# Window attention: another order of the copies and statistics ahead of the first image

## The diff under test

The diff below is whole but for blank lines and unchanged lines around.

- On TensorE, the wait for the one-hot copies of the values moves from before `query_tables` to after the first boundary.
- On ScalarE, the copy of one head's query rows into `work` becomes a function, `work_rows`, which in the opening is called between the queries and after the keys; in later boundaries it stays where it was. The six one-hot copies and the square root for images 1 to 3 move into the first boundary, between the value copies.
- On VectorE, `bn_stats` of image 1 is issued in pairs of tiles between the keys' rests; those of images 2 and 3 and all the aggregation stay behind the last rest. The bias is added after `split_tokens`; the reciprocal for images 1 to 3 moves behind the first boundary.

```diff
@@ -2270,9 +2270,10 @@
             keys_part(0, 0, 5)
             pe.wait_ge(s_w, 16 * 3)
             pe.wait_ge(s_oz, 1)
-            pe.wait_ge(s_og, 1)
             query_tables(0, 0)
             boundary(None, (0, 0))
+            pe.wait_ge(s_og, 1)
             with pe.Fori(0, B - 1) as i:
                 turn(i, False)
             turn(B - 1, True)
@@ -2312,6 +2313,12 @@
                 pr, a = n // 2, n % 2
                 nc.scalar.activation(pairs[:, pr, a * HALF:(a + 1) * HALF], psM[:, a, a:a + HALF], ACT.Copy
                                      ).then_inc(sg["pairs_ready"], 1)
+            def work_rows(i, half, x):
+                waiter(act, i)("pairs_ready", half * 6 + 2 * (x // 2) + 2)
+                nc.scalar.activation(work[0:64, x, 0:L], pairs[64 * (x % 2):64 * (x % 2) + 64, x // 2, :], ACT.Copy
+                                     ).then_inc(sg["work_ready"], 1)
             def fill(i, half, x, last_batch):
@@ -2346,10 +2353,9 @@
                 i, half = new
                 wait = waiter(act, i)
-                wait("pairs_ready", half * 6 + 6)
-                for x in range(HG):
-                    nc.scalar.activation(work[0:64, x, 0:L], pairs[64 * (x % 2):64 * (x % 2) + 64, x // 2, :], ACT.Copy
-                                         ).then_inc(sg["work_ready"], 1)
+                if old is not None:
+                    for x in range(HG):
+                        work_rows(i, half, x)
                 relative_rows(act, wait, half, 0, lambda o, x: nc.scalar.activation(o, x, ACT.Copy),
                               "table_rows_act")
                 wait("table_rows_act", (half + 1) * NTS)
@@ -2357,6 +2363,9 @@
                 wait("work_ready", half * HG + HG)
                 if old is not None:
                     waiter(act, old[0])("out_divided", old[1] * NPR + NPR)
+                else:
+                    act.wait_ge(s_sum3, 3)
                 for x in range(HG):
                     nc.scalar.activation(qhi[0:ONE, x, :], work[0:ONE, x, 0:L], ACT.Copy
                                          ).then_inc(sg["qhi_ready"], 1)
@@ -2364,6 +2373,14 @@
                     nc.scalar.activation(vhi[:, x, :, 0:64],
                                          psS[1][0:P, x % 2, 0:HG * HD].rearrange("p (h d) -> p h d", d=HD),
                                          ACT.Copy).then_inc(sg["vhi_ready"], 1)
+                    if old is None and x in (1, 2, 3):
+                        for hh in (2 * x - 2, 2 * x - 1):
+                            last = nc.scalar.activation(vhi[:, :, hh, 64:128], ohT, ACT.Copy)
+                        if x == 3:
+                            last.then_inc(s_og, 1)
+                    if old is None and x == 4:
+                        act.wait_ge(s_ln, 2)
+                        nc.scalar.activation(rstd[:, CH:NT], rstd[:, CH:NT], ACT.Sqrt).then_inc(s_sd, 1)
             def words(i, half, last_batch):
@@ -2448,15 +2465,11 @@
                 keys_part(0, 0, n)
             for n in range(6):
                 queries_part(0, 0, n)
+                if n:
+                    work_rows(0, 0, n - 1)
             keys_part(0, 0, 4)
             keys_part(0, 0, 5)
-            act.wait_ge(s_ln, 2)
-            nc.scalar.activation(rstd[:, CH:NT], rstd[:, CH:NT], ACT.Sqrt).then_inc(s_sd, 1)
-            act.wait_ge(s_sum3, 3)
-            for hh in range(HG):
-                last = nc.scalar.activation(vhi[:, :, hh, 64:128], ohT, ACT.Copy)
-            last.then_inc(s_og, 1)
+            work_rows(0, 0, HG - 1)
             boundary(None, (0, 0))
             with act.Fori(0, B - 1) as i:
                 turn(i, False)
@@ -2478,10 +2491,12 @@
                         link(last)
                 last.then_inc(s_sum if b == 0 else s_sum3, 1)
+            def moments(t0, t1):
+                for t in range(t0, t1):
+                    v.bn_stats(st[:, t, :], h[:, t, :]).then_inc(s_v, 1)
+                link.n += t1 - t0
             def statistics(b0, b1):
-                for t in range(b0 * CH, b1 * CH):
-                    v.bn_stats(st[:, t, :], h[:, t, :]).then_inc(s_v, 1)
-                link.n += (b1 - b0) * CH
                 dve.wait_ge(s_v, link.n)
                 for t in range(b0 * CH, b1 * CH):
                     v.bn_aggr(mv_[:, t, :], st[:, t, :]).then_inc(s_v, 1)
@@ -2496,6 +2511,7 @@
             combine(0)
             dve.wait_ge(s_sum, 1)
+            moments(0, CH)
             statistics(0, 1)
             roots(0, 1, 1)
             dve.wait_ge(s_bpw, 16)
@@ -2726,22 +2742,25 @@
             for c in range(CH):
                 normalise(0, c)
-            add_bias(0)
             for g in range(3):
                 split_tokens(0, g)
+            add_bias(0)
             combine(1)
+            dve.wait_ge(s_sum3, 1)
             for n in range(4):
                 keys_part(0, 0, n)
+                if n < 3:
+                    moments(CH + 2 * n, CH + 2 * n + 2)
             combine(2)
             combine(3)
             keys_part(0, 0, 4)
             keys_part(0, 0, 5)
             dve.wait_ge(s_sum3, 3)
+            moments(2 * CH, NT)
             statistics(1, B)
-            dve.wait_ge(s_og, 1)
             dve.wait_ge(s_oz, 1)
+            boundary(None, (0, 0))
             roots(1, B, 2)
-            boundary(None, (0, 0))
             with dve.Fori(0, B - 1) as i:
                 turn(i, False)
             turn(B - 1, True)
```

## The computation

```python
# x: (4, 750, 192) after the layer norm; 12 heads of 64
q, k, v = heads(x @ wq), heads(x @ wk), heads(x @ wv)
attn = einsum('bhid,bhjd->bhij', q, k) * scale
attn = attn + einsum('bhid,ijd->bhij', q, rpk) * scale   # rpk: rows of two tables
attn = softmax(attn)
out = einsum('bhij,bhjd->bhid', attn, v) + einsum('bhij,ijd->bhid', attn, rpv)
return merge_heads(out) @ wproj + bproj
```

## Baseline

| | |
|---|---|
| median of 3 runs | 1778.48 us (1774.12 to 1779.3) |
| profiled execution | 1779.27 us, its span 1777.5 us |
| busy in the span: TensorE, VectorE, ScalarE, GpSimd | 87%, 67%, 56%, 19% |
| granted TensorE clock, mean of the span | 0.915 |
| granted TensorE clock, 431 to 437 us | 0.50 (TensorE idle) |
| granted TensorE clock, 449 to 460 us | 1.00 |
| first exponential of the attention starts | 461.76 us |

### Its profile

How to read it: one execution, slowest core, us unless ns; L and a number is a source line. 1 busy time by engine, 2 the same in 40 slices (tenths; PEclk the granted TensorE clock), 3 DMA queues, 4 the chain that set the end, 5 groups by cost and what they waited for, 6 DMA issues and landing times. The chain is left out here.

```text
span 1777.5 us, 32284 instructions
## 1 busy us (share of the span) xinstructions
PE 1545.6 (87%) x10815; PEld 1432.0 (81%) x10816; DVE 1198.3 (67%) x2259; ACT 990.7 (56%) x1818; POOL 343.4 (19%) x507
## 2 busy tenths in 40 slices
PE   4873899945999999899999899899999999646997
PEld 4762899944899899898899899799999889526996
DVE  3878555547785786785787686687777587485553
ACT  6433222224777578577577678577668657262221
POOL 4130566650100110110010010010010000103443
PEclk6886899976998999999899999999999899757999
DMA  8203111145101101100110110110110100191121
GB/s 257 68 23 95 45 56 57 58 118 141 43 11 37 43 11 37 45 11 18 29 43 10 30 44 19 28 43 19 29 43 19 28 8 19 45 311 46 59 61 30
DMA packets 61940, 94.86 MB, mean 53 GB/s; under 512 B 15645, under 2 KB 46512, under 8 KB 61423
## 3 DMA queue, kind: packets, MB, share of 16 engines
q1 hardware_dynamic: 52606, 72.92, 13.9%
q0 software_dynamic: 9200, 20.21, 3.9%
HBM read 72.58 MB, written 21.06 MB: 53 GB/s over the span
## 5 line engine op out<-in xcount | busy, mean ns | idle before, releaser
L2690 DVE TENSOR_TENSOR a_Plo<-a_PT,a_Phi 125x756 fp32r<-125x756 f32 x288 | 281.9, 979 | 72.5 <-ACT a_PT L2415 71.5
L2415 ACT ACTIVATE a_Phi<-a_S 125x756 fp32r<-125x756 f32 x288 | 231.2, 803 | 152.0 <-PE a_O L2209 128.4
L2580 DVE TENSOR_REDUCE a_nmx<-a_M 125x1 f32<-125x752 f32 x248 | 232.7, 938 | 102.9 <-PE a_M L2084 101.9
L1904 POOL TENSOR_TENSOR a_qlo<-a_work,a_qhi 127x750 fp32r<-127x750 f32 x48 | 79.2, 1659 | 1012.6 <-PE a_S L2190 510.9
L2415 ACT ACTIVATE a_PT<-a_S 125x756 f32<-125x756 f32 x288 | 230.3, 800 | 0.0
L1129 PE MATMUL m_psG<-m_w,m_xT 128*128 x788 | 167.3, 351 | 5.1 <-issue 2.3
L2190 PE MATMUL a_S<-a_qhi,a_khi 128*125 128x378 f32 x576 | 153.5, 348 | 10.0 <-DVE a_nmx L2580 6.8
L2202 PE MATMUL a_O<-a_Phi,a_vhi 125*128 125x378 f32 x576 | 150.3, 342 | 1.4 <-issue 1.1
L2209 PE MATMUL a_O<-a_Plo,a_vhi 125*128 125x378 f32 x576 | 147.5, 337 | 0.4 <-DVE a_Plo L2690 0.2
L2190 PE MATMUL a_S<-a_qhi,a_klo 128*125 128x378 f32 x576 | 147.6, 338 | 0.0
L2190 PE MATMUL a_S<-a_qlo,a_khi 128*125 128x378 f32 x576 | 147.0, 336 | 0.0
(11 more groups left out here) (431 smaller groups left out, 3017.1 us busy)
## 6 DMA issues: line engine op xcount, KB each, us to landing
a_qhi<-a_rdens SPq DMA_DIRECT2D x48, 187.5 KB, 3.3
m_w<-in_m_w SPq DMA_DIRECT2D x16, 384.0 KB, 7.2
a_wkv<-a_w4k SPq DMA_DIRECT2D x8, 768.0 KB, 4.9
a_wq<-a_w4q SPq DMA_DIRECT2D x8, 768.0 KB, 6.3
a_wkv<-a_w4v SPq DMA_DIRECT2D x8, 768.0 KB, 5.9
m_w<-in_m_w SPq DMA_DIRECT2D x8, 576.0 KB
m_X<-m_xn SPq DMA_DIRECT2D x8, 504.0 KB
m_w<-in_m_w SPq DMA_DIRECT2D x16, 192.0 KB, 7.5
```

What stands on the lines that cost most here:

```text
L1904: pool.tensor_tensor(qlo[0:ONE, u % HG % QLO, :], work[0:ONE, u % HG, 0:L], qhi[0:ONE, u % HG, :].bitcast(F32), ALU.subtract).then_inc(sg[ ...
L2415: last = nc.scalar.activation(to[:, wd % 2, :].rearrange("p (a l) -> p a l", a=2), psS[wd % 2][0:P, :, 0:HP], ACT.Exp, scale=SCALE)
L2580: v.tensor_reduce(nmx[:, u % 2, c:c + 1], bank[0:P, :, 0:376], AX.XY, ALU.max, negate=True).then_inc(sg["max_ready"], 1)
L2690: v.tensor_tensor(Plo[:, wd % 2, :], PT[:, wd % 2, :], Phi[:, wd % 2, :].bitcast(F32), ALU.subtract).then_inc(sg["exp_rest"], 1)
```

## Timing with the edit

The kernel needs nearly the same time, 0.31% less.

The changed kernel takes 1769.96 us (median of 20 runs, 1761.73 to 1777.86), the kernel before 1775.98 us (20 runs, 1766.43 to 1779.69). The ratio of the two is 0.9969, 95% interval 0.9955 to 0.9982: 5.5 us less, between 3.2 and 8.0 (by the ratio; the two medians differ by 6.0). The gain is clear; whether it is above 0.3% is not, since the interval reaches across that bound.

A forecast was written before the change was run, and what follows sets the result against it. A chain across engines was taken to bound one opening of about 60 us, with VectorE pacing it after the change; 8.7 us gained less 1 us for the clock gives about 7.7 us, so 1770.8 us, range 1766 to 1775.5.

The forecast's parts named there:

- the main mechanism: Opening: table products and ScalarE's tables no longer wait for one-hot and query copies; VectorE then sets the pace.
- The slow case of the forecast: Boundary: clock stays at 1.2 GHz, TensorE's 9.07 us about double, copies add 2.3; 11.4 us loss against 8.7 gain, 1781 us.
- the gain behind the key rests: Opening, after the last key rest: VectorE's table copies end near 439.8, where tables were complete at 448.53; 8.7 us gained.
- the loss to the clock: Opening: TensorE still pauses for VectorE's table copies, so part may be granted 1.2 GHz; 1 us taken off.
- the loss to the query copies: Opening: query copies and pairs of moments between keys may delay keys and rests by some tenths; nothing taken off.

## Looking back

### Why the prediction came out as it did

The forecast was 1770.8 us, a gain of 7.7; measured were 1769.96 us and a gain of 5.5 us (3.2 to 8.0). The direction and the main mechanism held; one cost was taken too small. That the time itself came out within 0.8 us is in part luck: it was counted from 1778.48 us, the median of three runs, while twenty runs put the kernel before at 1775.98, and these 2.5 us covered a gain that was 2.2 us smaller than forecast.

**What makes the gain.** Before, TensorE could not start the position-table products of the first image until ScalarE had copied one-hot rows into the value buffer, and ScalarE could not do that until VectorE had finished the statistics of three images: TensorE stood for 13.25 us. The forecast said that the table products would no longer wait for this chain. With the one-hot copies alone put back ahead of the products, the opening grew by 4.94 of the 6.47 us that it had lost, TensorE stood for 10.46 us, and the kernel took 0.9993 of the time before (0.9977 to 1.0009). Taking that wait away is the main cause of the gain.

**What sets the pace then.** The forecast said VectorE, through the statistics that it does ahead of its table copies, and put the stretch from the late statistics to the first rounded query row at 8.7 us less. It shrank from 20.58 to 12.04 us, 8.54 less. Issuing the twelve late statistics three times added 6.33 us of work and moved the table copies by 6.24 us, which shows VectorE as the pacer. Moving six of the eighteen statistics between the key rests was taken as 1.6 us saved; with them put back the table copies came 1.55 us later, and between the rests they cost nothing.

**The step that missed.** "Query copies and pairs of moments between keys may delay keys and rests by some tenths" (moments are the `bn_stats` instructions), and the sum took nothing off for it. For the statistics it held; for the query copies the delay was 1.4 us in the changed kernel, and 1.0 to 1.4 over the four traces that have these copies. They stand on ScalarE between the queries, and TensorE's next products wait for ScalarE to empty the accumulator; so the last two pairs of keys are rounded later, and VectorE waits 1.42 us for them, at the very place that now paces the opening. With the query copies put back behind the keys this wait is gone, and the span from the first query product to the last key rests falls from 11.08 to 9.70 us, at a mean granted clock of 0.77 and 0.76; before the change it was 9.60 us, at 1.00. There the 5 us of copies fit beside VectorE's statistics and hold up nothing. So this part of the change buys nothing once the one-hot wait is gone and costs 1.0 to 1.4 us. This is read from one trace of each kernel; the run times do not resolve it (1771.64 us, median of ten runs, with the copies back behind the keys).

**The clock.** The forecast took off 1 us because TensorE would still pause for VectorE's table copies and part of the stretch might run at 1.2 GHz. The boundary, from the first rounded query row to the first exponential, took 13.70 us against 13.23, 0.47 more. TensorE had paused 3.45 us; the granted clock then averaged 0.78 from 431 to 437 us and 0.57 from 437 to 441 us, with TensorE busy throughout the latter, and from 441 us it was 1.00. The Trainium skill, "TensorE: Matmul & The Clock Gate", Part 1, says that the array falls to 1.2 GHz after idling and returns after sustained work; the trace agrees in kind, with the numbers just given. That the low clock reached into the boundary does not follow from the pause alone: with the query copies put back behind the keys TensorE paused the same 3.45 us, the clock averaged 0.71 during the table products that follow, and the boundary ran at 1.00 in 13.24 us. What decides this is open. The slow case of the forecast, half clock through the whole boundary, did not come.

**The sum.** 8.54 gained, 1.48 lost between the first query product and the last rests, 0.47 lost in the boundary and 0.12 ahead of the first key rest leave 6.47 us, which lies inside the measured interval of 3.2 to 8.0. Of the terms in the forecast's sum, the gain behind the key rests was nearly right (8.7 against 8.54), the loss to the clock was set too high (1 against 0.47), and the loss to the query copies stood at nothing. The other 5.7 us by which the two profiled spans differ lie outside this stretch: 3.3 us in unchanged code, whose cause no run shows, 1.4 us of an earlier DMA landing, the rest behind the opening. Whether the DMA landing is touched by the change is open: from the first addition for image 0 to that for image 1, which waits for it, it was 19.80 us in the one trace of before, and 17.81 to 18.81 in four traces with the changed code up to there.

**No new table load.** The square root moved into the boundary, between copies and ahead of the exponentials. The Trainium skill, "ScalarE: Activation LUTs", section "Table sets: the hidden batching unit", says that cheap functions such as copies are in every set, while the square root and the exponential anchor different ones. The trace agrees: there are three loads of 1283 ns at the exponentials' line before and after, and none beside the moved root.

### What to carry to other kernels

Look at what a wait protects and put it in front of the first reader: the one-hot rows were needed only by the value products, not by the table products, and one misplaced wait tied three engines into a chain. When such a chain is cut, ask at once which engine paces next, and test it by adding known work there. Filling an engine's gaps is free only if nobody waits for what comes next on it: statistics between VectorE's rests cost nothing, copies between the instructions with which ScalarE empties TensorE's accumulators cost 1.0 to 1.4 us.

### What the runs showed of the hardware

- One kernel's executions spread by more than this change is worth. In the rounds of the experiments the kernel before took between 1770.25 us at a mean clock of 0.933 and 1786.22 us at 0.906, and the clock alone does not order them (1785.50 us at 0.924). A step of 0.3% had to be read from the stretch of the trace that the change touches, not from one pair of spans.
- Nearly the same instruction order met a different clock in the boundary: 0.57 over 4 us in the changed kernel, and 1.00 from 438.5 to 442.5 us, just behind the first rounded query row, in the kernel with only the query copies put back behind the keys. It was worth about 0.5 us either way.
